# Decay attention with the modulation computed inside its program, and its constants counted on two semaphores

## What was changed

The modulation's program is gone, and its steps stand at the head of each engine's list in the decay attention's program, on scratch tiles that the attention uses later. SyncE issues the two loads of the modulation first and then ten constants, and later the store of the modulation, for which it waits before the first row of x. ScalarE issues the six column loads, computes the exponential, and then issues the loads of the value weights and the late ones. The output and second feed-forward biases, the block mask, the first feed-forward bias and the output weights are counted on a late semaphore. GpSimd waits for it where it adds the output bias, TensorE where it multiplies by the output weights. GpSimd no longer waits for the early count.

```diff
--- before.py
+++ after.py
@@ -98,68 +98,6 @@
     def start(self, eng):
         for lane, sem in enumerate(self.sem):
             eng.sem_inc(sem, 1 + lane * len(self.names))
-
-
-def modulation_phase(nc, a, mod_rows):
 ...
@@ -237,10 +175,19 @@
         def bank(p, n):
             return ps[:, 4 * p + n, :]
 
+        scratch = hidden[1][:].rearrange("p m t -> p (m t)")
+        wmod, mod = scratch[:, 0:6 * D], scratch[0:B, 6 * D:12 * D].rearrange("b (k n) -> b k n", k=6)
+        cT, ex, one_ex, silu = (scratch[:, 12 * D + B * i:12 * D + B * (i + 1)] for i in range(4))
+        sign, size = (qm[1][0:B, i, 0:2 * D].rearrange("b (k n) -> b k n", k=2) for i in range(2))
+        gates = mod[:, 2::3, :]
+        mod_loaded, mod_exp, mod_steps, mod_summed, mod_stored = (ctx.enter_context(nc.semaphore("a_" + n)) for n in
+                                                                  ("mod_loaded", "mod_exp", "mod_steps", "mod_summed", "mod_stored"))
+
         def chunked(ap):
             return ap.rearrange("p (c n) -> p c n", c=CH)
 
         ld_const = ctx.enter_context(nc.semaphore("a_const_loaded"))
+        ld_late = ctx.enter_context(nc.semaphore("a_late_loaded"))
         picks_ready = ctx.enter_context(nc.semaphore("a_picks_ready"))
         pads_zero = ctx.enter_context(nc.semaphore("a_pads_zero"))
         x_loaded, x_stored = sems("x_loaded"), sems("x_stored")
@@ -287,7 +234,8 @@
         def last(steps, events):
             return max(events, key=lambda event: steps.place[event])
 
-        N_CONST = 16 * (3 + 7 + 2 + 8 + 6 + 12 + 1 + 1)
+        N_CONST = 16 * (3 + 7 + 6 + 8 + 1)
+        N_LATE = 16 * (2 + 8 + 4 + 1)
         block = ctx.enter_context(nc.Block())
 
         def run(eng, stages):
@@ -314,24 +262,38 @@
                 step(it, p, n)
             return go
 
-        def vector_loads(eng):
+        def column_loads(eng):
             for i, n in enumerate(("ln1_w", "ln1_b", "ln2_w", "ln2_b", "q_b", "k_b")):
                 eng.dma_start(cols[:, i:i + 1], a[n].rearrange("(p a) -> p a", a=1)).then_inc(ld_const, 16)
+
+        def value_loads(eng):
             for half in rounds:
                 for block in range(2):
                     cs = slice(D // 2 * half, D // 2 * half + D // 2)
-                    hs = slice(LH // 2 * half, LH // 2 * half + LH // 2)
                     into = [t[:, cs].rearrange("p (m r k) -> p m r k", m=LR, r=2)[:, :, block, :] for t in (vw, rows[:, 0, :])]
                     eng.dma_start(into[0], a["v_w"][:, cs].rearrange("p (r m k) -> p r m k", m=LR, r=2)[:, block], allow_slow_non_contiguous=True).then_inc(ld_const, 16)
                     eng.dma_start(into[1], a["v_b"].rearrange("(a n) -> a n", a=1)[:, cs].rearrange("a (r m k) -> a r m k", m=LR, r=2)[:, block].broadcast_to([P, LR, LK]),
                                   allow_slow_non_contiguous=True).then_inc(ld_const, 16)
+            eng.dma_start(decb[:], a["dec_b"].rearrange("(a n) -> a n", a=1).broadcast_to([P, LH])).then_inc(ld_const, 16)
+
+        def late_loads(eng):
+            for n, b in ((1, "o_b"), (2, "f2_b")):
+                eng.dma_start(rows[:, n, :], a[b].rearrange("(a n) -> a n", a=1).broadcast_to([P, D])).then_inc(ld_late, 16)
+            for half in rounds:
+                for block in range(2):
+                    hs = slice(LH // 2 * half, LH // 2 * half + LH // 2)
                     eng.dma_start(blockmask[:, hs, :].rearrange("p (m r) w -> p m r w", m=LR)[:, :, block, :],
-                                  a["c_blockmask"][:, hs, :].rearrange("p (r m) w -> p r m w", m=LR)[:, block], allow_slow_non_contiguous=True).then_inc(ld_const, 16)
-            eng.dma_start(decb[:], a["dec_b"].rearrange("(a n) -> a n", a=1).broadcast_to([P, LH])).then_inc(ld_const, 16)
-            eng.dma_start(f1b[:], a["f1_b"].rearrange("(m p) -> p m", p=P), allow_slow_non_contiguous=True).then_inc(ld_const, 16)
+                                  a["c_blockmask"][:, hs, :].rearrange("p (r m) w -> p r m w", m=LR)[:, block], allow_slow_non_contiguous=True).then_inc(ld_late, 16)
+            eng.dma_start(f1b[:], a["f1_b"].rearrange("(m p) -> p m", p=P), allow_slow_non_contiguous=True).then_inc(ld_late, 16)
+            for half in rounds:
+                for m in blocks:
+                    rows_in = slice(16 * (LR * half + m), 16 * (LR * half + m) + 16)
+                    eng.dma_start(ow[rows_in, :], a["o_w"].rearrange("(s r m k) n -> s m r k n", s=2, r=2, m=LR)[half, m]).then_inc(ld_late, 16)
 
         @block.sync
         def _(sync):
+            sync.dma_start(cT, a["c"].rearrange("b d -> d b"), allow_slow_non_contiguous=True).then_inc(mod_loaded, 16)
+            sync.dma_start(wmod, a["wmod"]).then_inc(mod_loaded, 16)
             loads = [
                 (ident, a["c_ident"]), (upto, a["c_upto"]), (after, a["c_after"]),
                 (headmask, a["c_headmask"]), (pick1, a["c_pick"]),
@@ -340,16 +302,13 @@
             ]
             for dst, src in loads:
                 sync.dma_start(dst[:], src, allow_slow_non_contiguous=True).then_inc(ld_const, 16)
-            sync.dma_start(rows[:, 1, :], a["o_b"].rearrange("(a n) -> a n", a=1).broadcast_to([P, D])).then_inc(ld_const, 16)
-            sync.dma_start(rows[:, 2, :], a["f2_b"].rearrange("(a n) -> a n", a=1).broadcast_to([P, D])).then_inc(ld_const, 16)
-            for half in rounds:
-                for m in blocks:
-                    rows_in = slice(16 * (LR * half + m), 16 * (LR * half + m) + 16)
-                    sync.dma_start(ow[rows_in, :], a["o_w"].rearrange("(s r m k) n -> s m r k n", s=2, r=2, m=LR)[half, m]).then_inc(ld_const, 16)
             for steps in (M, V, S, G):
                 steps.start(sync)
             for p in range(2):
                 sync.sem_inc(x_stored[p], 16)
+            sync.wait_ge(mod_steps, 11)
+            sync.dma_start(mod_rows, mod.rearrange("b k n -> b (k n)")).then_inc(mod_stored, 16)
+            sync.wait_ge(mod_stored, 16)
 
             def s_load(it, p):
                 b = it * 2 + p
@@ -380,6 +339,7 @@
                 gp.tensor_tensor(h[p][:], xn[p][:], modb[p][:, 0:1, :].broadcast_to([P, CH, D]), ALU.add).then_inc(G.sig(p, "h"), 1)
 
             def s_hob(it, p):
+                gp.wait_ge(ld_late, N_LATE)
                 gp.wait_ge(G.sem[p], G.at("h", it, p))
                 gp.tensor_tensor(hob[p][:], h[p][:], rows[:, 1:2, :].broadcast_to([P, CH, D]), ALU.add).then_inc(G.sig(p, "hob"), 1)
 
@@ -424,7 +384,6 @@
                 gp.memset(vaug[p][:, :, 0:1, :], 0.0)
                 gp.memset(vaug[p][:, :, 1:, :].rearrange("p c (h z) w -> p c h z w", z=2)[:, :, :, 1, :], 0.0)
             gp.memset(minus_half[:], -0.5).then_inc(pads_zero, 1)
-            gp.wait_ge(ld_const, N_CONST)
             run(gp, [(f"rstd{n}", at_step(inverse_root, n)) for n in (1, 2, 3)]
                 + [("h", s_h), ("hob", s_hob), ("phiq", s_phiq), ("phik", s_phik), ("qf", s_qf), ("qb", s_qb), ("x1f", s_x1f), ("xo", s_xo)]
                 + [(f"p{n}", at_step(padded, i)) for i, n in enumerate(("s1", "s2", "s3", "r0", "r1", "r2"))])
@@ -574,6 +533,24 @@
                 ve.wait_ge(G.sem[p], G.at("x1f", it, p))
                 ve.tensor_tensor(hn[p][:], chunked(bank(p, 2)), hob[p][:], ALU.add).then_inc(V.sig(p, "y"), 1)
 
+            ve.wait_ge(mod_exp, 1)
+            ve.tensor_scalar(one_ex, ex, 1.0, None, ALU.add).then_inc(mod_steps, 1)
+            ve.wait_ge(mod_steps, 1)
+            ve.reciprocal(ex, one_ex).then_inc(mod_steps, 1)
+            ve.wait_ge(mod_steps, 2)
+            ve.tensor_tensor(silu, cT, ex, ALU.mult).then_inc(mod_steps, 1)
+            ve.wait_ge(mod_summed, 1)
+            for k in range(2):
+                ve.tensor_copy(mod[:, 3 * k:3 * k + 3, :].rearrange("b k n -> b (k n)"), bank(0, k)[0:B, 0:3 * D]).then_inc(mod_steps, 1)
+            ve.wait_ge(mod_steps, 5)
+            for k in (1, 4):
+                ve.tensor_scalar(mod[:, k, :], mod[:, k, :], 1.0, None, ALU.add).then_inc(mod_steps, 1)
+            ve.tensor_scalar(sign, gates, 0.0, 2.0, ALU.is_ge, ALU.mult).then_inc(mod_steps, 1)
+            ve.scalar_tensor_tensor(size, gates, -1.0, gates, ALU.mult, ALU.max).then_inc(mod_steps, 1)
+            ve.wait_ge(mod_steps, 9)
+            ve.tensor_scalar(size, size, 0.25, None, ALU.max).then_inc(mod_steps, 1)
+            ve.wait_ge(mod_steps, 10)
+            ve.scalar_tensor_tensor(gates, sign, -1.0, size, ALU.add, ALU.mult).then_inc(mod_steps, 1)
             ve.wait_ge(ld_const, N_CONST)
             ve.wait_ge(pads_zero, 1)
             ve.tensor_reduce(placemask[:], headmask[:].rearrange("p (r m) -> p m r", r=LR), AX.X, ALU.add)
@@ -654,7 +631,11 @@
                 ac.wait_ge(M.sem[p], M.at(f"f1_{m}", it, p))
                 ac.activation(hidden[p][:, m, :], bank(p, (2 + m) % 4), ACT.Gelu, bias=f1b[:, m:m + 1]).then_inc(S.sig(p, f"gelu{m}"), 1)
 
-            vector_loads(ac)
+            column_loads(ac)
```

(10 more changed lines are left out.)

## What the kernel has to compute

```python
mod = (_silu(L0_c) @ L0_wmod).reshape(L0_c.shape[0], 6, 1, -1)
sa, ca, ga, sb, cb, gb = (mod[:, 0], mod[:, 1], mod[:, 2], mod[:, 3], mod[:, 4], mod[:, 5])
ga = (2 * (ga >= 0) - 1) * jnp.maximum(jnp.abs(ga), 0.25)
gb = (2 * (gb >= 0) - 1) * jnp.maximum(jnp.abs(gb), 0.25)
h = _layernorm(x, axis=-1) * (1 + ca) + sa
x = x + ga * _L0_attn_ref(h, ...)
h = _layernorm(x, axis=-1) * (1 + cb) + sb
x = x + gb * _L0_ffn_ref(h, ...)
return x
```

```python
x_n = _ln(x, ln1_w, ln1_b)
q, k, v = split(x_n @ q_w + q_b), split(x_n @ k_w + k_b), split(x_n @ v_w + v_b)
lam = jnp.maximum(jax.nn.sigmoid(x_n @ dec_w + dec_b), LAM_MIN)
out = _lion(elu(q) + 1, elu(k) + 1, v_ext, lam)     # bidirectional, decaying linear attention
attn = num / den
x = residual + (attn @ o_w + o_b)
x2 = _ln(x, ln2_w, ln2_b)
return x + (gelu(x2 @ f1_w + f1_b) @ f2_w + f2_b)
```

## Where the time went without the edit

| What | Before |
|---|---|
| Time, median of 3 runs (range) | 3858.31 us (3854.31 to 3863.71) |
| Profiled execution: its own time | 3873.67 us |
| Span of its records | 3871.8 us |
| Mean granted TensorE clock | 0.953 |
| Busy share of the span: TensorE matmul, VectorE, ScalarE, GpSimd | 91%, 76%, 69%, 37% |
| Chain that ended last, by engine | PE 55%, issue 8%, DVE 4%, POOL 3% |
| First constant of the decay attention issued | 13.80 us |
| First row of x issued | 28.34 us |
| First ScalarE step of the first row (L595) | 55.30 us |

### Its profile

The page is one execution under the profiler, slowest core; times in us unless marked ns, Lnnn a source line. Parts: engine busy times, 40 slices in busy tenths (PEclk is TensorE's granted clock), DMA queues, the critical chain, the costliest instruction groups (busy, mean ns, idle before and its releaser), DMA issues.

```text
span 3871.8 us, 76786 instructions
## 1 busy us (share of the span) xinstructions
PE 3541.5 (91%) x22284; PEld 1591.1 (41%) x22284; DVE 2943.6 (76%) x5953; ACT 2683.1 (69%) x4834; POOL 1428.3 (37%) x1236
## 2 busy tenths in 40 slices
PE   3898898888659999998999999899999999999997
PEld 2555555555423333333333333333333333333332
DVE  3656666566348888887788888878888887888885
ACT  1655555555217888876788887668888766888885
POOL 2333333333143334344433334443433444433432
PEclk9999999999759999998999999989999988999998
DMA  1000000000133444443444444334334443344441
GB/s 28 9 17 9 17 17 9 17 17 9 36 60 60 63 65 61 66 68 59 66 63 63 62 65 72 59 61 67 60 60 68 68 66 60 59 60 66 61 62 30
DMA packets 165186, 191.81 MB, mean 50 GB/s; under 512 B 34672, under 2 KB 89200, under 8 KB 164736
## 3 DMA queue, kind: packets, MB, share of 16 engines
q1 hardware_dynamic: 150784, 184.45, 29.5%
q10 hardware_dynamic: 13952, 1.87, 0.3%
HBM read 23.66 MB, written 8.44 MB: 8 GB/s over the span
## 4 chain that ended last, share of the span: by engine, by line
PE 55%; issue 8%; DVE 4%; POOL 3%; ACT 1%; DMA 1%; SPq 0%; DVEq 0%; POOLq 0%; ACTq 0%
PE b_ps L1424 21%; PE b_ps L1453 17%; PE b_ps L1406 4%; PE b_ps L1497 3%; PE b_ps L1491 2%; PE b_ps L1505 2%; PE b_ps L1477 2%; PE b_ps L1484 2%; DVE b_mx L1238 2%; PE b_ps L1461 1%; ACT b_nrows L1349 1%; PE b_ps L1438 1%; DVE b_hx L1221 0%; DVE b_xi L1221 0%; DVE b_stats L1208 0%
## 5 line engine op out<-in xcount | busy, mean ns | idle before, releaser
L1238 DVE TENSOR_REDUCE b_mx<-b_ps 128x1 f32<-128x512 f32 x3072 | 1955.4, 684 | 361.4 <-PE b_ps L1424 339.4
L1317 ACT ACTIVATE b_prob<-b_ps 128x512 f32<-128x512 f32 x3072 | 1665.3, 594 | 400.1 <-PE b_ps L1438 390.7
L1424 PE MATMUL b_ps<-b_kst,b_qst 48*128 48x512 f32 x3072 | 1172.4, 460 | 79.8 <-DVE b_mx L1238 58.6
L1438 PE MATMUL b_ps<-b_qst,b_kst 50*128 50x512 f32 x3072 | 1164.8, 456 | 2.0 <-ACT b_prob L1317 2.0
L1424 PEld LDWEIGHTS b_ps<-b_kst,b_qst 48*128 48x128 f32 x3072 | 481.2, 191 | 971.5 <-DVE b_mx L1238 775.8
L1453 PE MATMUL b_ps<-b_prob,b_vaug 128*32 128x512 f32 x6144 | 844.2, 622 | 0.0
L1155 POOL TENSOR_TENSOR b_qp<-b_qf,b_splitter 128x512 f32<-128x512 f32 x96 | 99.9, 1041 | 1132.0 <-ACT b_qf L1333 1132.0
L1438 PEld LDWEIGHTS b_ps<-b_qst,b_kst 50*128 50x128 f32 x3072 | 482.0, 189 | 15.8 <-ACT b_prob L1317 12.2
L555 DVE TENSOR_TENSOR a_hidden<-a_ps,a_dec 128x512 f32<-128x512 f32 x256 | 174.9, 690 | 234.3 <-PE a_ps L753 134.1
L633 ACT ACTIVATE a_absd<-a_ps 128x512 f32<-128x512 f32 x256 | 152.5, 596 | 223.9 <-PE a_ps L742 203.3
L1453 PEld LDWEIGHTS b_ps<-b_prob,b_vaug 128*32 128x32 f32 x6144 | 122.1, 109 | 275.3 <-issue 187.5
(11 more groups left out here) (213 smaller groups left out, 4762.4 us busy)
## 6 DMA issues: line engine op xcount, KB each, us to landing
b_kst<-b_kp SPq DMA_DIRECT2D x576, 128.0 KB, 4.5
b_qst<-b_qp SPq DMA_DIRECT2D x576, 128.0 KB, 4.5
a_x<-in_x SPq DMA_DIRECT2D x16, 256.0 KB, 3.0
x_mid<-a_xn SPq DMA_DIRECT2D x16, 256.0 KB, 2.3
b_xi<-x_mid SPq DMA_DIRECT2D x16, 256.0 KB, 2.9
b_xo<-x_mid SPq DMA_DIRECT2D x16, 256.0 KB, 2.7
out<-b_hx SPq DMA_DIRECT2D x16, 256.0 KB, 2.6
a_modb<-mod_rows SPq DMA_DIRECT2D x16, 192.0 KB, 3.5
```

Source lines behind the costliest of these rows:

```text
L1238: ve.tensor_reduce(mx[s % 2][:, k // CH, k % CH:k % CH + 1], s1_bank[(PAIRS * s + k) % SRING], AX.X, ALU.max).then_inc(max_done.sem, 1)
L1317: ac.activation(prob[n % PRING][:, k % 4, :], s2_bank[(PAIRS * s + k) % SRING], ACT.Exp).then_inc(exp_done.sem, 1)
L1424: pe.matmul(s1_bank[(PAIRS * s + k) % SRING], qst[s % RING][rows, h % 4, c * P:(c + 1) * P].bitcast(FP32R), kst[s % RING][rows, h % 4, :]. ...
L1438: pe.matmul(s2_bank[(PAIRS * s + k) % SRING], kst[s % RING][rows, j, c * P:(c + 1) * P].bitcast(FP32R), qst[s % RING][rows, j, :].bitcast( ...
```

## Measured

The edit hardly moved the run time (-0.36%).

The changed kernel took 3847.27 us (median of 12 runs, 3835.92 to 3857.75); the kernel before, measured beside it, 3863.95 us (12 runs, 3854.31 to 3866.81). The ratio is 0.9964 with a 95% interval of 0.9952 to 0.9976: faster by 0.36%, some 14 us by the ratio. The profiled execution took 3845.66 us with a span of 3843.8 us, at a mean granted TensorE clock of 0.955 (0.953 before).

What follows compares the result with a forecast made beforehand. TensorE leads the whole span's waits (55%), but the opening bounds where the change acts. Value loads 11 us sooner plus 9 us less constants' wait made 20 us, from 3858.3 to about 3838 us, range 3827 to 3849 us.

Steps and rivals of the forecast that it cites:

- the start of the sum: Whole kernel: the time before the change, 3858.3 us, from which the forecast took 20 us.
- What bounds the kernel where the change acts: Opening before the first row statistics (42.62 us): engines but GpSimd idle, so time saved there moves everything behind by as much.
- The value loads begin about 11 us sooner: Opening: scattered value-weight loads start right behind the exponential (ended 5.36 us) instead of at 16.64 us; 11 us in the sum.
- Without the late constants and with less queueing the early ones need 8 to 10 us less: VectorE's wait for constants: early semaphore drops blockmask, feed-forward bias and output weights; 9 us in the sum.
- The row of x and its modulation land about when the constants do: Opening, behind the modulation's store: they land near 20 to 21 us, with the first constants, and cap the gain.
- Little stall at the late constants: GpSimd's output bias, 9.2 us after the first statistics: late constants needed near 32 us, little stall expected.
- The other side: Long loops: clock 0.945 instead of 0.953 costs about 18 us, GpSimd held 10 us; near 3868 us; slower given 0.03.

## Review

### Why the forecast had the direction and not the size

The forecast was 20 us less, 3838 us; measured were some 14 us (ratio 0.9964), 3847.27 us, and the range of 3827 to 3849 us held it narrowly. Some of the distance in the time is the start of the sum: it began from 3858.3 us, the median of three runs, and the kernel before took 3863.95 us in the twelve beside the changed one. The rest is mostly one term, sized at twice its worth. The gain itself is the opening: the constants no longer wait for the modulation's program to end (10.6 us), and the first row no longer waits for the late ones (4.4 us).

- *What bounds the kernel where the change acts: the opening, and a shift there goes through to the end.* Right, and this is the main cause of the measured gain. The first row statistics came at 28.52 instead of 42.62 us, 14.1 us sooner, and the last store but one of the decay attention at 968.44 instead of 982.54 us, again 14.1 us; the attention between them took 939.92 us in both traces, where other traces scatter from 934.5 to 948.6. Over many runs two more kernels bear it out. With one semaphore for all constants the opening was 7.1 us shorter and the ratio 0.9986 (5 us, interval -1 to 11). With the value bias in one piece it was 23.7 us shorter and the ratio 0.9945 (21 us, interval 15 to 28). One kernel does not fit as well: with the two semaphores but the modulation left in its own program the opening was 2.0 us shorter and the time 8.5 and 6.2 us by the ratios of two sets of runs, and only the second interval takes in the 2.0 us. That surplus of 4 to 6 us is not explained; the later waits by themselves, in the kernel before, gave a ratio of 0.9996 (0.9981 to 1.0010).
- *The value loads begin about 11 us sooner, right behind the exponential.* Right: 6.05 against 16.64 us, 10.6 us.
- *Without the late constants and with less queueing the early ones need 8 to 10 us less.* This is the step that failed: the sum had 9 us for it, and it measured 4.4. From the first value load to the end of VectorE's wait it was 23.95 us before (16.64 to 40.59) and still 19.56 us after (6.05 to 25.61): 4.4 us. I had read the long issues of the blockmask and the feed-forward bias as their own cost, and they were the queue behind something else: the four blockmask loads took 5.68 us to issue in the changed kernel and 2.13 us in the one that loads the value bias in one piece. That something is the value bias, sent to all partitions in four broadcasts of 32-byte pieces. With it loaded as whole rows and put in order on VectorE, the early constants were in by 12.52 us, and the whole kernel took 3838.97 us. With the value weights loaded whole instead, and the broadcasts left, only by 23.84 us (one trace). Both edits take away the same number of small pieces, so their number is not the cause.
- *The row of x and its modulation land about when the constants do, near 20 to 21 us, and cap the gain there.* The order held, the moment did not: the constants were in at 25.61 us, and the modulation row came last, 0.80 us after VectorE was ready for it. So the constants were not the only thing late. Had they been in by 21 us, this row would still have held the statistics to about 28.5 us, and the sum had nothing for that. The cause was not the modulation's own length. Its store was issued at 12.52 us and landed 11.8 us later, against 1.8 us before, and the row of x is issued behind it. With the bias in one piece the store landed in 2.1 us, with the value weights in one piece in 11.0. So the same broadcasts set both ends of the wait. The sum of what was measured is 10.6 + 4.4 - 0.9 = 14.1 us, where 0.9 is what the row of x added (2.91 us from the end of the wait to the statistics, 2.03 before).
- *Little stall at the late constants.* Right: GpSimd's first use came 9.2 us behind the statistics, as before, and in the kernel with one count for all constants the last of them was in at 33.52 us, 4 us ahead of that use (37.70).
- *The other side: a lower granted clock and a stall of GpSimd.* Neither came. The mean clock was 0.955 against 0.953 in the two profiled executions, and over the twelve runs of the changed kernel it averaged 0.953, beside 0.954 and 0.955 for the kernel before in two later sets; so the gain is not a higher clock either. The time given for this case was added up wrongly: 3838 + 18 + 10 us is 3866 us, not 3868.

The two halves of the change work together. The two semaphores without the fold shortened the opening by 2.0 us, since the constants still began behind the modulation; the fold with one count by 7.1 us, since the row then waited for the output weights; both together by 14.1 us.

The broadcasts went out from ScalarE and the store from SyncE, and yet the store came late beside them. The Trainium skill has this in its page "DMA: Bandwidth & Descriptors", section "Issuing engines are not separate DMA queues": whichever engine issues a transfer, all run on the same 16 DMA engines and interleave. The traces agree: the store took 11.8 us to land beside the broadcasts and 2.1 us without them. Whether the broadcasts are slow in the making of their pieces or in the reading of the same few bytes stays open; no run here tells the two apart.

### What to carry to other kernels

A load that is late need not be the one that is slow: before sizing what a smaller wait saves, look how long each transfer ahead of it took to land, and time the suspect by replacing it alone. When serial preparation is folded into the program behind it, its store and its loads meet whatever now runs beside them: here a store that landed in 1.8 us alone took 11.8 us. For a vector that all partitions need in another order, try one load of whole rows, put in order on an engine that is idle: here that was worth 9.6 us of opening for 0.30 us of copies. And an equal length in one pair of traces proves little where the same stretch scatters by 14 us over others.

### What was not expected of the hardware

The 16 DMA engines were on the mean far from full while everything waited for them. After the change, by windows of the opening (window, length, busy time of TensorE matmul, its weight load, VectorE, ScalarE and GpSimd, granted clock, DMA share, GB/s):

```profile
6.00:12.50 6.50, 2.74 (x4) 0.43 (x4) 3.19 (x11) 0.21 (x1) 0.00 (x0) 1.00 0.38 79
12.50:19.00 6.50, 0.00 (x0) 0.00 (x0) 0.00 (x0) 0.00 (x0) 0.00 (x0) 1.00 0.32 53
19.00:25.00 6.00, 0.00 (x0) 0.00 (x0) 0.00 (x0) 0.00 (x0) 0.00 (x0) 1.00 0.22 33
```

With the bias in one piece, the same first two windows:

```profile
6.00:12.50 6.50, 2.74 (x4) 0.42 (x4) 3.19 (x11) 0.17 (x1) 0.00 (x0) 1.00 0.69 148
12.50:19.00 6.50, 0.00 (x0) 0.00 (x0) 2.38 (x7) 0.00 (x0) 0.00 (x0) 0.57 0.69 137
```

With four broadcasts of 16 KB each among the loads, the engines' mean share was 0.22 to 0.38 for 19 us, with the store and the other loads trickling between; without them the share was 0.69 and the bytes moved at 1.9 and 2.6 times the rate. In the run that left the broadcasts without the scattered value weights, ScalarE's queue moved 823 packets from 8 to 16 us, some 100 per us; with the scattered weights and no small broadcasts it moved 874 from 7 to 8 us. And a chip whose runs of one and the same kernel spread over 20 us and more in 3850 shows a shift of 2 us only in the trace, not in the time.
